# A routed feed-forward kernel: a split wait for an expert's weights, and other places for eight high parts and the chunk loads behind them

## The chip, the cores and the metric

The kernel runs on one core of a Trainium2 chip. The metric is the device time of one execution in microseconds (us); lower is better. The engines are TensorE (PE, with its weight loads as PEld), VectorE (DVE), ScalarE (ACT), GpSimd (POOL) and SyncE (SP). Each runs its own list of instructions in order, and they wait for each other through semaphores.

## The reference

Inputs are 1024 rows of 256 float32 values and the weights. Each row goes through two blocks, and each block adds its output to the row.

```python
x = x + xattn(layernorm(x))      # 4 token-id classes, each with its own 256x256 matrix
x = x + ffn(layernorm(x))
def ffn(x):
    base_y = silu_mul(x @ base_gate_up) @ base_down          # H=256, I=512
    probs = softmax(x @ gate_w)                              # 8 experts
    w, idx = top_k(probs, 2); w = w / w.sum()
    for e in range(8):
        y = silu_mul(x @ expert_gate_up[e]) @ expert_down[e]
        out = out + comb[:, e:e+1] * y                       # comb: w at the two chosen experts
    return out + base_y
```

With the reference's inputs 271, 268, 246, 255, 244, 236, 244 and 284 of the 2048 routed rows go to the eight experts (worked out from the reference).

## The kernel before, in words

All products are done in three passes over split operands: a value is the sum of a *high part* (rounded to PE's format) and a *low part* (the rest), and PE adds low x high, high x low and high x high.

**Weights.** The weights of the feed-forward block come as *chunks* of 128x1024 values, three to a set: two for the up product (gate and up together), one for the down product. Set 0 is the shared network, sets 1 to 8 are the experts, so chunk h belongs to set h // 3. A chunk is loaded into one of four raw buffers, then its high part `w_hi` is written (by ACT in `high_chunk`, L539, or by POOL in `high_part`, L430), then its low part `w_lo` (DVE for chunks 0 and 1, POOL in `low_part`, L441, for all others, in order of h). The semaphore `w_los` counts POOL's low parts, so "`w_los` at k" means that chunks up to k + 1 are complete. Six sets have a place of their own; experts 6 to 8 (chunks 18 to 26) take the places of experts 1 to 3, and POOL waits for the end of those experts' tiles (`f_dn`) before it overwrites them. Chunks 18 to 26 get both parts from POOL. Chunks up to 17 are loaded by SP (`load_chunk`, L309), later ones by POOL (`load_late`, L488); a load waits until the low part of the chunk four before it, which used the same raw buffer, is written.

**Tiles.** After the first block and the routing, PE runs 31 tiles of 128 rows: six shared ones (t = 0 to 5), 23 routed ones (t = 6 to 28, n = t - 6 from 0), two more shared ones. Routed tiles are sorted by expert: with the counts above the experts have 3, 3, 2, 2, 2, 2, 2 and 3 tiles, so expert 7 begins with n=14 and expert 8 with n=16; n=19 to 22 hold no rows and are computed all the same. For a routed tile PE does, in this order (`routed`): the up products of tile t into `ps_up`, the transposes of the rows of tile t+1 into `ps_xT`, the down products of tile t-1 into `ps_dn`, the transposes of the activated values of tile t into `ps_at`. ACT and DVE follow with the parts of these (`fx_high`, `fa_high`, `fx_low`, `fa_low`), SiLU (`gate`) and the gating (`f_gated`); ACT's `evict` copies the finished tile to `y_out`.

**Queues.** SP works in order: for each routed tile a row load (`load_x`, L334), a row store (`store_y`, L339) that waits for the eviction, and in the first tiles a chunk load. ACT's list has the high parts of chunks 10 to 17 between the routed tiles. After the last expert POOL gathers the stored rows (L520), DVE mixes them into the rows (`mix`, L1083) and POOL scatters the result to the output (L526).

Of the kernel before, what the change touches and what calls it, by code (L numbers as in the profile page):

```python
# [20 lines left out]
def xattn_moe_ffn(nc, x, token_ids, ctx_w, gate_w, base_gate_up, base_down, expert_gate_up, expert_down, out):  # L21
# [15 lines left out]
    NCH = 3  # L37
# [3 lines left out]
    RAW = 4  # L41
# [6 lines left out]
    RT_TILES = TOPK * NT + E - 1  # L48
# [6 lines left out]
    T_R0, T_R1 = LEAD, LEAD + RT_TILES  # L55
# [19 lines left out]
    with ExitStack() as ctx:  # L75
# [150 lines left out]
        DVE_CH = 2  # L226
# [69 lines left out]
        def _(sp):  # L296
# [5 lines left out]
            def load_chunk(h):  # L302
                if h == 2:
                    sp.wait_ge(c_T, KC)
                if RAW <= h < RAW + DVE_CH:
                    sp.wait_ge(w_los_dve, h - RAW + 1)
                if h >= RAW + DVE_CH:
                    sp.wait_ge(w_los, h - RAW - DVE_CH + 1)
                sp.dma_start(raw_slot(h), chunk_src(h)).then_inc(ld_raw[h], 16)  # L309
# [22 lines left out]
            def load_x(n):  # L332
                row = sp.value_load(tab_row[0:1, ds(n, 1)], min_val=0, max_val=DUMMY * P)
                sp.dma_start(x_in, xs[ds(row, P), :]).then_inc(f_in, 16)  # L334

            def store_y(n):
                sp.wait_ge(f_y, n + 1)
                to = sp.value_load(tab_dst[0:1, ds(n, 1)], min_val=0, max_val=RT_TILES * P)
                sp.dma_start(ys[ds(to, P), :], y_out).then_inc(f_yst, 16)  # L339
# [8 lines left out]
            sp.wait_ge(st_zero, 16)  # L348
            sp.wait_ge(t_to, 1)

            def step(n):
                sp.wait_ge(f_xT, n + 3)
                load_x(n + 3)
                store_y(n)

            for n in range(EARLY_CH - PAD_CH - RAW):
                step(n)
                load_chunk(PAD_CH + RAW + n)
            with sp.Fori(EARLY_CH - PAD_CH - RAW, RT_TILES - 3) as n:
                step(n)  # L360
            for n in range(RT_TILES - 3, RT_TILES):
                store_y(n)
# [168 lines left out]
        def _(act):  # L531
# [163 lines left out]
                fx_high(t + 1)  # L695
                evict(t - 1, t - (T_R0 + 1), first=isinstance(t, int) and t == T_R0 + 1)

            WITH_CH = EARLY_CH - PAD_CH
            CH_BY_TILE = [1, 2, 2, 1, 1, 1]
            assert sum(CH_BY_TILE) == WITH_CH  # L700
            for n, count in enumerate(CH_BY_TILE):
                routed(T_R0 + 1 + n)
                for h in range(PAD_CH + sum(CH_BY_TILE[:n]), PAD_CH + sum(CH_BY_TILE[:n]) + count):
                    high_chunk(h)
            EXP_AT = T_R0 + 10
            with act.Fori(T_R0 + 1 + len(CH_BY_TILE), EXP_AT) as t:
# [433 lines left out]
        def _(pe):  # L1140
# [141 lines left out]
            def fx_turn(t):  # L1282
                n = moved_tile(t)
                if isinstance(t, int) and t >= T_R1:
                    src = xa[:, LEAD + t - T_R1, :]
                else:
                    pe.wait_ge(f_in, (n + 1) * 16)
                    src = x_in
                turn(ps_xT, src, KC).then_inc(f_xT, 1)

            def f_up_cols(t, col, halves=range(2)):

                if isinstance(t, int) and t < LEAD:
                    pair, c = x2_cols(t)
                    q = next(q for q in range(NP) if mains_to[q] > t)
                    pe.wait_ge(r_xh, q)
                    ready = (r_xl, q)
                else:
                    pair, c = (xT_hi, xT_lo), 0
                    n = moved_tile(t)  # L1300
                    pe.wait_ge(f_xh, n + 1)
                    ready = (f_xl, n + 1)
                for half in halves:
                    at = lambda k: col + (k * GU + half * HALF)
                    product(ps_up[:, half * HALF:(half + 1) * HALF], lambda k: cols(pair, c + k * P),
                            lambda k: (w_hi[:, ds(at(k), HALF)], w_lo[:, ds(at(k), HALF)]), KC, *ready).then_inc(f_up, 1)

            def f_down(t, col, *free):
                pe.wait_ge(f_ah, t + 1)
                pe.wait_ge(*free)  # L1310
                at = lambda k: col + (KC * GU + k * D)
                product(ps_dn[:, 0:D], lambda k: cols((aT_hi, aT_lo), k * P),
                        lambda k: (w_hi[:, ds(at(k), D)], w_lo[:, ds(at(k), D)]), FC, f_al, t + 1).then_inc(f_dn, 1)
# [80 lines left out]
            def expert(reg):  # L1394
                return pe.snap(reg, min_val=1, max_val=E)

            def first_col(e1):
                return ((e1 + (RING - 1)) % RING + 1) * WCOLS

            def routed(t, n, dn_col, free, last=False):  # L1400
                e1 = expert(nxt_reg)
                pe.wait_ge(w_los, e1 * NCH + (NCH - DVE_CH))
                f_up_cols(t, pe.snap(first_col(e1)))
                if dn_col is None:
                    dn_col = pe.snap(first_col(expert(now_reg)))
                pe.reg_mov(now_reg, e1)
                if not last:
                    load_expert(n + 1)
                fx_turn(t + 1)
                if free is not None:  # L1410
                    f_down(t - 1, dn_col, *free)
                f_turn(t)
# [6 lines left out]
            routed(T_R1 - 1, RT_TILES - 1, None, (f_y, RT_TILES - 2), last=True)  # L1419
            f_up_cols(T_R1, 0)  # L1420
            fx_turn(T_R1 + 1)
            f_down(T_R1 - 1, pe.snap(first_col(expert(now_reg))), f_y, RT_TILES - 1)
            f_turn(T_R1)
            for t in range(T_R1 + 1, T_ALL):
                f_up_cols(t, 0)
# [31 lines left out]
```

## Time and profile before

| | |
|---|---|
| median of 3 runs | 235.12 us (234.06 to 235.61) |
| the profiled execution | 235.0 us, of which the span of the trace is 232.4 us |
| PE, busy share of the span | 87% |
| POOL | 68% |
| DVE | 49% |
| ACT | 42% |
| HBM traffic | 134 GB/s over the span |

The span is what the trace covers; the time of the execution also has what lies around it. Busy shares are means over stages of very different kinds, so the tables by stage and the waits say more than they do.

### The profile page before, as it was taken

The page shows a single profiled execution, that of the slowest core. Times are in us where ns is not written, and L with a number is a line of the kernel's source. Part 1 is how long each engine was busy: PE and PEld are TensorE (multiplying, and loading weights), DVE is VectorE, ACT ScalarE, POOL GpSimd, SP SyncE. Part 2 cuts the span into 40 slices and gives each one's busy share as a digit, 9 for nine tenths or more (in the row PEclk, how much of TensorE's full clock was granted, in tenths as well). Part 3 has the DMA queues.
Part 4 walks back from the last instruction along what each step waited for, and adds up shares of the span by engine and source line. Part 5 has one row for each costly group of instructions (what it writes and reads, how often), then busy time and mean ns, then how long its engine had stood idle before and what let it go on. Part 6 is the DMA issues. An engine that isn't in the chain of part 4 may idle for free.

```text
span 232.4 us, 4656 instructions
## 1 busy us (share of the span) xinstructions
PE 203.2 (87%) x1252; PEld 171.1 (74%) x1253; DVE 112.7 (49%) x311; ACT 97.6 (42%) x189; POOL 157.3 (68%) x135
## 2 busy tenths in 40 slices
PE   7796798999999888999999999975949999999930
PEld 2365587798898757879888988864847988889720
DVE  4776958866775832432333423340331444334870
ACT  2785353566442203566663383430321343433300
POOL 5487992983877596458768998999980047571660
PEclk9999999999999999999999999997985999999975
DMA  5987247022223636346665444441110125442220
GB/s 160 351 306 225 60 170 250 11 82 93 90 107 133 216 115 229 133 141 222 232 217 183 124 146 135 143 134 38 45 45 0 45 85 163 136 135 71 90 90 23
DMA packets 19323, 31.22 MB, mean 134 GB/s; under 512 B 2640, under 2 KB 14416, under 8 KB 19312
## 3 DMA queue, kind: packets, MB, share of 16 engines
q1 hardware_dynamic: 14480, 18.49, 24.4%
q0 software_dynamic: 3840, 11.67, 15.4%
q10 hardware_dynamic: 992, 0.93, 1.3%
q8 instruction: 6, 0.10, 0.2%
q14 instruction: 5, 0.04, 0.1%
HBM read 22.82 MB, written 8.26 MB: 134 GB/s over the span
## 4 chain that ended last, share of the span: by engine, by line
PE 37%; POOL 29%; issue 11%; DVE 10%; DMA 5%; ACT 2%; ACTq 1%; POOLq 1%; SPq 1%; DVEq 0%
PE ps_up L1154 20%; PE ps_dn L1154 11%; POOL w_lo L441 9%; POOL w_hi L430 9%; POOL raw L520 3%; PE ps_at L1145 3%; POOL out_dram L526 2%; POOL xres L409 2%; DMA xres<-in_x_dram,row_no 2%; PE ps_xT L1145 2%; DVE w_lo L727 1%; POOL io L409 1%; POOL raw L488 1%; DMA io<-rows_in 1%; DMA rows_done<-io 1%
## 5 line engine op out<-in xcount | busy, mean ns | idle before, releaser
L441 POOL TENSOR_TENSOR w_lo<-raw,w_hi 128x1024 fp32r<-128x1024 f32 x25 | 60.3, 2420 | 14.5 <-ACT w_hi L539 10.7
L1154 PE MATMUL ps_up<-w_lo,xT_hi 128*128 (+2 forms) x126 | 41.9, 415 | 10.2 <-POOL w_lo L441 7.0
L727 DVE TENSOR_TENSOR aT_lo<-ps_at,aT_hi 128x512 fp32r<-128x512 f32 (+1 forms) x37 | 25.2, 682 | 46.3 <-ACT aT_hi L539 46.2
L952 DVE TENSOR_TENSOR hid<-hid,ps_up 128x512 f32<-128x512 f32 x31 | 21.3, 687 | 45.0 <-PE ps_up L1154 43.7
L1154 PE MATMUL ps_up<-w_hi,xT_lo 128*128 (+2 forms) x126 | 38.2, 385 | 0.2 <-DVE xT_lo L727 0.2
L1154 PE MATMUL ps_up<-w_hi,xT_hi 128*128 (+2 forms) x126 | 38.1, 384 | 0.0
L1154 PEld LDWEIGHTS ps_up<-w_lo,xT_hi 128*128 128x128 f32 x126 | 22.3, 198 | 15.4 <-issue 12.7
L430 POOL TENSOR_TENSOR w_hi<-raw,zeros 128x1024 fp32r<-128x1024 f32 x13 | 31.2, 2402 | 0.5 <-PE ps_dn L1154 0.3
L623 ACT ACTIVATE hid<-ps_up 128x512 f32<-128x512 f32 x31 | 18.5, 598 | 30.5 <-PE ps_up L1154 30.5
L520 POOL DMA_INDIRECT raw<-rows_done,slots x16 | 15.2, 951 | 21.3 <-issue 19.4
L539 ACT ACTIVATE aT_hi<-ps_at 128x512 fp32r<-128x512 f32 (+1 forms) x37 | 21.8, 589 | 16.9 <-PE ps_at L1145 16.7
L1154 PE MATMUL ps_dn<-w_lo,aT_hi 128*128 (+1 forms) x146 | 27.0, 302 | 1.4 <-ACT aT_hi L539 1.4
L1154 PEld LDWEIGHTS ps_up<-w_hi,xT_lo 128*128 128x128 f32 x126 | 23.9, 196 | 4.9 <-DVE xT_lo L727 0.4
L1154 PEld LDWEIGHTS ps_up<-w_hi,xT_hi 128*128 128x128 f32 x126 | 23.8, 195 | 4.7
L1154 PE MATMUL ps_dn<-w_hi,aT_lo 128*128 (+1 forms) x146 | 24.6, 285 | 1.3 <-DVE aT_lo L727 1.1
L1145 PE MATMUL ps_at<-ident,hid 128*128 128x128 f32 x146 | 22.2, 274 | 3.8 <-DVE hid L859 2.4
L539 ACT ACTIVATE xT_hi<-ps_xT 128x256 fp32r<-128x256 f32 (+1 forms) x31 | 12.9, 417 | 27.3 <-PE ps_xT L1145 27.3
L1154 PE MATMUL ps_dn<-w_hi,aT_hi 128*128 (+1 forms) x146 | 24.4, 283 | 0.0
L1154 PEld LDWEIGHTS ps_dn<-w_lo,aT_hi 128*128 128x128 f32 x146 | 20.9, 192 | 2.6 <-ACT aT_hi L539 1.8
L1154 PEld LDWEIGHTS ps_dn<-w_hi,aT_lo 128*128 128x128 f32 x146 | 20.4, 191 | 1.9 <-DVE aT_lo L727 1.9
L453 POOL DMA_INDIRECT rows_in<-xa,slots x16 | 15.5, 971 | 8.2 <-issue 4.1
L1154 PEld LDWEIGHTS ps_dn<-w_hi,aT_hi 128*128 128x128 f32 x146 | 20.5, 191 | 0.0
(213 smaller groups left out, 277.6 us busy)
## 6 DMA issues: line engine op xcount, KB each, us to landing
raw<-_ffn_expert_gate_up_dram SPq DMA_DIRECT2D x10, 512.0 KB, 3.5
raw<-_ffn_expert_gate_up_dram POOLq DMA_DIRECT2D x6, 512.0 KB, 3.8
io<-rows_in SPq DMA_DIRECT2D x23, 128.0 KB, 2.0
rows_done<-io SPq DMA_DIRECT2D x23, 128.0 KB, 1.8
raw<-n_L_ffn_expert_down_dram SPq DMA_DIRECT2D x5, 512.0 KB, 3.6
raw<-n_L_ffn_expert_down_dram POOLq DMA_DIRECT2D x3, 512.0 KB, 3.9
raw<-in_ctx_dram SPq DMA_DIRECT2D x1, 1024.0 KB, 8.5
raw<-_L_ffn_base_gate_up_dram SPq DMA_DIRECT2D x2, 512.0 KB, 9.6
```

Source lines behind the costliest of these rows:

```text
L409: g.indirect_dma_start(out=dst, out_offset=None, in_=x_flat, in_offset=bass.IndirectOffsetOnAxis(ap=row_no[:, a:a + 1].bitcast(U32), axis= ...
L430: g.tensor_tensor(w_hi[:, w:w + CH].rearrange("p (f d) -> p f d", d=D), raw[:, (h % RAW) * CH:(h % RAW + 1) * CH].rearrange("p (f d) -> p ...
L441: g.tensor_tensor(w_lo[:, w:w + CH], raw[:, (h % RAW) * CH:(h % RAW + 1) * CH], w_hi[:, w:w + CH], ALU.subtract).then_inc(w_los, 1)
L453: g.indirect_dma_start(out=xs[:, :], in_=xa[:, i, :], in_offset=None, out_offset=bass.IndirectOffsetOnAxis(ap=slots[:, i, k:k + 1].bitcast ...
L520: g.indirect_dma_start(out=got[:, TOPK * i + k, :], out_offset=None, in_=ys[0:RT_TILES * P, :], in_offset=bass.IndirectOffsetOnAxis(ap=slo ...
L526: g.indirect_dma_start(out=flat_out, in_=xres[:, i, :], in_offset=None, out_offset=bass.IndirectOffsetOnAxis(ap=row_no[:, NX + i:NX + i + ...
L539: a.activation(out, src, ACT.Copy).then_inc(done, 1)
L623: a.activation(hid[:, 0:I], ps_up[:, 0:I], ACT.Silu).then_inc(f_silu, 1)
L727: v.tensor_tensor(out, src, hi, ALU.subtract).then_inc(done, 1)
L952: v.tensor_tensor(hid[:, 0:I], hid[:, 0:I], ps_up[:, I:GU], ALU.mult).then_inc(f_act, 1)
L1145: last = nc.tensor.transpose(dst[:, k * P:(k + 1) * P], src[:, k * P:(k + 1) * P], ident[:, :])
L1154: last = m(dst, lhs(k)[a], rhs(k)[b], start=(n == 0 and k == 0), stop=(n == len(parts) - 1 and k == ks - 1))
```

## The change

PE's wait for an expert's weights is split: up products wait for the first two chunks, and the third is waited for ahead of the expert's down products. On ACT the high part of chunk 10 moves ahead of the second routed tile, those of chunks 11 to 17 follow in the next four tiles. On SP the loads of chunks 14 to 17 stand ahead of the row store of their step, and the last two in one step.

```diff
@@ SP @@
-            def step(n):
+            def step(n, *chunks):
                 sp.wait_ge(f_xT, n + 3)
                 load_x(n + 3)
+                for h in chunks:
+                    load_chunk(h)
                 store_y(n)
 
-            for n in range(EARLY_CH - PAD_CH - RAW):
-                step(n)
-                load_chunk(PAD_CH + RAW + n)
-            with sp.Fori(EARLY_CH - PAD_CH - RAW, RT_TILES - 3) as n:
+            step(0, 14)
+            step(1, 15)
+            step(2, 16, 17)
+            with sp.Fori(3, RT_TILES - 3) as n:
                 step(n)
@@ ACT @@
-            WITH_CH = EARLY_CH - PAD_CH
-            CH_BY_TILE = [1, 2, 2, 1, 1, 1]
+            high_chunk(PAD_CH)
+            WITH_CH = EARLY_CH - PAD_CH - 1
+            CH_BY_TILE = [2, 2, 1, 2]
@@ PE @@
             def routed(t, n, dn_col, free, last=False):
                 e1 = expert(nxt_reg)
-                pe.wait_ge(w_los, e1 * NCH + (NCH - DVE_CH))
+
+                pe.wait_ge(w_los, e1 * NCH + (NCH - 1 - DVE_CH))
                 f_up_cols(t, pe.snap(first_col(e1)))
+                e0 = None
                 if dn_col is None:
-                    dn_col = pe.snap(first_col(expert(now_reg)))
+                    e0 = expert(now_reg)
+                    dn_col = pe.snap(first_col(e0))
+                    whole = pe.snap(e0 * NCH + (NCH - DVE_CH))
                 pe.reg_mov(now_reg, e1)
                 if not last:
                     load_expert(n + 1)
                 fx_turn(t + 1)
+                if e0 is not None:
+                    pe.wait_ge(w_los, whole)
                 if free is not None:
                     f_down(t - 1, dn_col, *free)
                 f_turn(t)
@@ PE, after the routed tiles @@
-            f_down(T_R1 - 1, pe.snap(first_col(expert(now_reg))), f_y, RT_TILES - 1)
+            e0 = expert(now_reg)
+            pe.wait_ge(w_los, e0 * NCH + (NCH - DVE_CH))
+            f_down(T_R1 - 1, pe.snap(first_col(e0)), f_y, RT_TILES - 1)
```

How the instructions stand on three engines, before and with the change:

ACT, from the SiLU of the first routed tile on (`w_hi<-raw` is the high part of the chunk whose `ld_raw` it waits for, `io<-ps_dn` is the eviction). Before:

```order
L623 ACTIVATE hid<-ps_up 128x512 [waits f_up]
L539 ACTIVATE xT_hi<-ps_xT 128x256 [waits f_xT]
L539 ACTIVATE aT_hi<-ps_at 128x512 [waits f_at]
L623 ACTIVATE hid<-ps_up 128x512 [waits f_up]
L539 ACTIVATE xT_hi<-ps_xT 128x256 [waits f_xT]
L633 ACTIVATE io<-ps_dn 128x256 [waits f_dn]
L539 ACTIVATE w_hi<-raw 128x1024 [waits ld_raw10]
L539 ACTIVATE aT_hi<-ps_at 128x512 [waits f_at]
```

With the change:

```order
L625 ACTIVATE hid<-ps_up 128x512 [waits f_up]
L541 ACTIVATE xT_hi<-ps_xT 128x256 [waits f_xT]
L541 ACTIVATE w_hi<-raw 128x1024 [waits ld_raw10]
L541 ACTIVATE aT_hi<-ps_at 128x512 [waits f_at]
L625 ACTIVATE hid<-ps_up 128x512 [waits f_up]
L541 ACTIVATE xT_hi<-ps_xT 128x256 [waits f_xT]
L635 ACTIVATE io<-ps_dn 128x256 [waits f_dn]
L541 ACTIVATE w_hi<-raw 128x1024 [waits ld_raw11]
L541 ACTIVATE w_hi<-raw 128x1024 [waits ld_raw12]
```

Chunk 10's high part now stands ahead of an `aT_hi`, an SiLU, an `xT_hi` and an eviction that it stood behind, and chunks 11 and 12 stand where chunk 10 stood.

SP, from the row load of n=3 on (`io<-rows_in` loads rows, `rows_done<-io` stores them, `raw` is a chunk). Added and removed rows of the first two steps:

```order
 L334 DMA io<-rows_in 128x256
+L309 DMA raw<-in_L_ffn_expert_down_dram 128x4x256 [waits w_los]
 L338 TENSOR_LOAD tab_dst [waits f_y]
 L338 ISA x2
 L339 ISA
 L339 DMA rows_done<-io 128x256
-L309 DMA raw<-in_L_ffn_expert_down_dram 128x4x256 [waits w_los]
 L333 TENSOR_LOAD tab_row [waits f_xT]
```

The load of chunk 14 moves past one row store, which now waits behind the load's own wait for `w_los`.

PE, in the loop over routed tiles, from the transposes of the next tile's rows to the first down product. Before:

```order
L1145 MATMUL ps_xT<-ident,io 128x128 [waits f_in]
L1145 MATMUL ps_xT<-ident,io 128x128
L1310 REGISTER_ALU [waits f_ah]
L1154 ISA [waits f_y]
L1154 REGISTER_ALU
L1154 MATMUL ps_dn<-w_lo,aT_hi 128x256
```

With the change:

```order
L1148 MATMUL ps_xT<-ident,io 128x128 [waits f_in]
L1148 MATMUL ps_xT<-ident,io 128x128
L1418 ISA
L1313 REGISTER_ALU [waits f_ah,w_los]
L1157 ISA [waits f_y]
L1157 REGISTER_ALU
L1157 MATMUL ps_dn<-w_lo,aT_hi 128x256
```

One register instruction is added, and an instruction that waited for `f_ah` waits for `w_los` too.

## Rows read from the trace of the kernel before

**Rows 1.** The page's chain that ended last: shares of the span by engine.
```profile
PE 37%; POOL 29%; issue 11%; DVE 10%; DMA 5%; ACT 2%; ACTq 1%; POOLq 1%; SPq 1%; DVEq 0%
```

**Rows 2.** PE's waits, 84 to 215 us: for whom, us, times, longest.
```profile
PE ps_up L1154 <- POOL w_lo L441: 7.0, 2, 4.1
```

**Rows 3.** Timeline of PE: start us, length, line, operation, [idle before].
```profile
90.18 0.71 PE L1154 MATMUL ps_up<-w_lo,xT_hi 128*128 x2
...
105.43 0.71 PE L1154 MATMUL ps_up<-w_lo,xT_hi 128*128 x2
...
134.60 0.71 PE L1154 MATMUL ps_up<-w_lo,xT_hi 128*128 x2
...
140.43 0.73 PE L1154 MATMUL ps_up<-w_lo,xT_hi 128*128 x2
...
159.33 1.22 PE L1154 MATMUL ps_up<-w_lo,xT_hi 128*128 x2 [4.11 <-POOL w_lo L441]
...
165.72 0.71 PE L1154 MATMUL ps_up<-w_lo,xT_hi 128*128 x2
...
173.73 1.22 PE L1154 MATMUL ps_up<-w_lo,xT_hi 128*128 x2 [2.91 <-POOL w_lo L441]
...
181.35 0.71 PE L1154 MATMUL ps_up<-w_lo,xT_hi 128*128 x2
...
186.20 0.71 PE L1154 MATMUL ps_up<-w_lo,xT_hi 128*128 x2
```

**Rows 4.** Stretches: length; busy PE, PEld, DVE, ACT, POOL; PEclk; DMA; GB/s.
```profile
159.40:164.00 4.60, 4.60 (x15) 3.70 (x16) 0.07 (x1) 0.60 (x1) 4.52 (x3) 0.65 0.00 0
...
173.80:180.00 6.20, 6.20 (x18) 4.94 (x19) 0.69 (x1) 0.92 (x2) 0.00 (x0) 0.52 0.00 0
```

**Rows 5.** Timeline of POOL, the low and high parts.
```profile
81.81 9.36 POOL L441 TENSOR_TENSOR w_lo<-raw,w_hi 128x1024 fp32r<-128x1024 f32 x4 [2.86 <-DVE back L1073]
96.30 2.40 POOL L441 TENSOR_TENSOR w_lo<-raw,w_hi 128x1024 fp32r<-128x1024 f32 x1 [5.13 <-ACT w_hi L539]
...
124.09 0.54 POOL L488 DMA_DIRECT2D raw<-_ffn_expert_gate_up_dram  x1 [0.30 <-POOL w_lo L441]
124.89 2.39 POOL L430 TENSOR_TENSOR w_hi<-raw,zeros 128x1024 fp32r<-128x1024 f32 x1 [0.26 <-PE ps_dn L1154]
...
150.76 2.40 POOL L441 TENSOR_TENSOR w_lo<-raw,w_hi 128x1024 fp32r<-128x1024 f32 x1
...
166.26 2.40 POOL L441 TENSOR_TENSOR w_lo<-raw,w_hi 128x1024 fp32r<-128x1024 f32 x1
...
171.08 2.34 POOL L441 TENSOR_TENSOR w_lo<-raw,w_hi 128x1024 fp32r<-128x1024 f32 x1
```

**Rows 6.** PE's waits over the whole span: "issue" is no releaser in the trace.
```profile
PE ps_up L1154 <- issue: 1.5, 5, 0.8
```

**Rows 7.** The chain that ended last, in order of time: start, length, what.
```profile
186.45 2.75 PE ps_up L1154 x12
189.20 0.22 PE ps_xT L1145 x2
```

**Rows 8.** Timeline of ACT.
```profile
89.17 0.38 ACT L539 ACTIVATE xT_hi<-ps_xT 128x256 fp32r<-128x256 f32 x1 [1.01 <-PE ps_xT L1145]
90.46 0.60 ACT L539 ACTIVATE aT_hi<-ps_at 128x512 fp32r<-128x512 f32 x1 [0.91 <-PE ps_at L1145]
...
100.02 2.00 ACT L539 ACTIVATE w_hi<-raw 128x1024 fp32r<-128x1024 f32 x2
```

**Rows 9.** SP's timeline, the load of chunk 10; and the chain, a row load.
```profile
84.20 0.34 SPq L309 DMA_DIRECT2D raw<-_ffn_expert_gate_up_dram  x1
...
100.31 2.78 DMA io<-rows_in
```

**Rows 10.** Landing times of chunk loads (80 to 135 us), then of row stores.
```profile
DMA to landing us min/median/max: 3.2/3.9/5.2
...
DMA to landing us min/median/max: 1.8/2.2/3.6
```

**Rows 11.** Timeline of POOL, the first scatter to the output.
```profile
215.77 0.99 POOL L526 DMA_INDIRECT out_dram<-xres,row_no  x1 [5.83 <-DVE xres L1083]
```

More of the change, by code:

```diff
@@ L702, in _ @@
                 routed(T_R0 + 1 + n)
-                for h in range(PAD_CH + sum(CH_BY_TILE[:n]), PAD_CH + sum(CH_BY_TILE[:n]) + count):
+                for h in range(PAD_CH + 1 + sum(CH_BY_TILE[:n]), PAD_CH + 1 + sum(CH_BY_TILE[:n]) + count):
                     high_chunk(h)
```

## The prediction, made before the changed kernel was run

> **What bounds the kernel now.** I read the page first. Its chain of waits [rows 1] puts TensorE (PE) and GpSimd (POOL) far ahead of the rest, 37% and 29% of the span: the end is set by those two in turn. Then the waits of PE over the routed tiles [rows 2]: its `ps_up` products wait 7.0 us for POOL's low parts, in two waits, the longest 4.1 us. Then PE's timeline [rows 3], one row at the start of some tiles' first up products (n counts routed tiles from 0). Undisturbed, a tile takes 186.20 - 181.35 = 4.85 us. Against that pitch:
>
> - n=1 to n=4: 105.43 - 90.18 = 15.25, three tiles would be 14.55, so 0.70 lost;
> - n=4 to n=10: 29.17 against 29.10, 0.07 lost;
> - n=10 to n=11: 5.83, 0.98 lost (ACT loads the table for Exp there; the change does not touch it);
> - n=11 to n=14: 18.90 against 14.55, 4.35 lost, ended by `POOL w_lo`;
> - n=14 to n=15: 6.39, 1.54 lost, and n=16 to n=17: 7.62, 2.77 lost. Both follow the waits, and the granted clock there is 0.65 and 0.52 of full speed [rows 4]: part of these stretches ran at 1.2 GHz and not at 2.4;
> - n=15 to n=16: 8.01, 3.16 lost, again ended by `POOL w_lo`.
>
> So PE stands still or runs slowly for 0.70 + 4.35 + 1.54 + 3.16 + 2.77 = 12.52 us over work that the change touches.
>
> What is POOL late with? [rows 5] Chunk h is matrix h of the weights, three to an expert, and is needed by its expert's first tile. POOL makes the low parts in order of h. The row of four at 81.81 is chunks 6 to 9, until 91.17; chunk 10 starts at 96.30, after 5.13 us of idleness that ACT's high part ended. After chunk 17 POOL makes both parts of chunks 18 to 26, from 124.89 on, without a gap worth naming. Chunk 22's low ends at 153.16, 25's at 168.66, 26's at 173.42; PE starts n=16 right after that, at 173.73.
>
> **The change, part by part.**
>
> *Waits of PE.* The up products of expert 7 (n=14; e1=7) now need chunk 22 instead of 23, those of expert 8 (n=16) chunk 25 instead of 26. At POOL's old times alone n=14 finds 22 done (153.16 against 159.33 - 4.35 = 154.98). n=16 would find 25 done at 168.66 and start 0.31 later, as it now does after 26: at 168.97, 4.76 us earlier. The third chunk is waited for ahead of the down product, which PE runs a tile later: its `f_down` for n stands behind the up products of n+1. For n=14 that is some 8 us after its up products, when chunk 23, one chunk behind 22, is long done. The new wait costs one more register instruction and a wait for each of 22 tiles. The row nearest to its price is a gap on PE put down to "issue": 1.5 us in 5 places, 0.3 us each, of which 0.8 the longest [rows 6]. From below it is nothing: the loop already has register instructions that wait at the same place, and in the chain the transposes (0.22 us) follow the up products (2.75 us) at once [rows 7], and nothing but products fills the pitch of 4.85 us. I take 0, and 22 x 0.3 = 6.6 us for the far end.
>
> *High parts on ACT.* [rows 8] Chunk 10's moves from behind the first eviction (it ended at 96.3) to behind `xT_hi` of n=1, which ends at 89.17 + 0.38 = 89.55. ACT's next instruction started at 90.46 and the part takes 1.0 us (the pair: 2.00), so it fills an idle place and pushes the next by 0.1. Its data are there: issued at 84.20 [rows 9] and landed within 3.2 to 5.2 us [rows 10], by 89.4. The others move a tile up: 11 and 12 to 95.2, 13 and 14 to 100.0, 15 to 104.9, 16 and 17 to 109.7 (100.02 plus one and two pitches). Three tiles have a pair where two had; a pair costs PE at most the 0.07 us of [rows 3]'s second stretch, so 0.15 us for all.
>
> *Chunk loads on SP.* Loads 14 to 17 now stand ahead of the row store of their step, 17 a step earlier. What waits behind a load is that store, then the eviction two places on, then PE's down. Load 14 needs the low part of 10 (done at 93.6, below); the store behind it is due at 95.3. 15 needs 11 (98.7), store due 100.1; 16 and 17 need 12 and 13 (103.5), store due 105. None is late. In the old order load 14 waited for low part 10 until 98.7 and held up the next row load, issued at 100.31, which landed 2.78 us later [rows 9] and cost PE the 0.70 us. In the new order that row load goes out at about 98.9, lands by 101.7, and PE wants it at 90.18 + 2 x 4.85 + 2.75 = 102.6: the 0.70 comes back. Stores landed in 1.8 to 3.6 us [rows 10]; issued at about 106, the third is there by 109.6, when the eviction that needs it is due at 109.3.
>
 By it load 17, out at 104.5, is in by 109.7 at the row's 5.2 us, and the sum would be 0.4 us worse or a little more if all of it reached PE. The row load of 2.78 us, issued 1.6 us behind a chunk load, agrees in kind; I take nothing, since an eviction that is late by 0.4 us leaves PE's next down product, 2.5 us on, in time.
>
> *POOL.* With low parts of 2.40 us, late loads issued in 0.85 us (0.30 idle and 0.54 as in [rows 5]; 1.1 taken for a down chunk): 10 runs from 91.2 to 93.6; 11 waits for ACT until 96.3, to 98.7; 12 to 101.1; 13 to 103.5; 14 and its issue to 106.8; 15 to 110.1; 16 waits for ACT until 110.8, with its issue to 114.3; 17 with its issue to 117.5; chunk 18 starts at 117.8, where it started at 124.89. POOL is **7.1 us earlier** from there on. Chunk 18's old start is put down to `PE ps_dn`; but the issue ahead of it ended at 124.63 and reading the register takes the other 0.26. The true condition is the end of expert 1's tiles (271 of the reference's 2048 routed rows, so three tiles; past by 105), and later ones (six and eight tiles) are met by 120 and 129.
>
> *The sum.* Without the losses n=14 starts at 159.33 - 0.70 - 0.07 - 4.35 = 154.2; chunk 22 is ready at 146.1. n=16 starts at 163.9, chunk 25 lets it start at 168.97 - 7.1 = 161.9, **2.0 us ahead**, so 0 is left of either wait, and with them goes the slow clock. Chunk 26, ready at 166.3, is wanted at 163.9 + 4.85 + 2.97 = 171.7. Gain 12.52, less 0.15: **12.4 us**. What follows hangs on PE: gathers wait for the stored rows of n=15 and n=18, and the final scatters start after DVE's mix (215.77, [rows 11]), which stands behind the last products; POOL itself idles there. So the tail shifts as a whole. The profiled execution took 235.0 us, 2.6 more than its span and 0.1 under the median of 235.12: 235.0 - 12.4 = **222.6 us**.
>
> **The rivals.**
>
> *POOL is not freed by ACT* (it is held by PE, as the row at 124.89 says, or by loads): the chain from chunk 18 on keeps its old times. Then n=14 gains 4.35 + 1.54 but has to give it back at n=16, which starts at 168.97, 4.76 earlier than before, and pays the slow clock again: 235.0 - 4.8 = **230.2**. For it: the releaser named. Against: POOL's own issue ended only 0.26 us ahead of it, and the tile counts. With a shift between 0 and 5.1 us, from which on PE no longer waits, the time is 230.2 less the shift, down to 225, or to 223 where a short wait leaves the clock alone. 0.14, of it 0.04 for the whole 230.2.
>
> *ACT or SP stand in the first tiles*: a load lands later than the 5.2 us of [rows 10] and ACT waits for it in front of an `aT_hi` that PE needs. Slack is some 1 us each; loads one us over it at two places cost 2, and if PE then also cools, 1.5 to 2.8: **225 to 227**. Against: each load leaves 5.5 us or more before the part that needs it (15 at 99.4 for 104.9, the tightest). 0.05.
>
> *Slower: PE's queue.* The added register instructions stop PE from running ahead in all 22 tiles. At 0.3 us each 222.6 + 6.6 = 229.2; it decides the sign from 12.4 / 22 = 0.56 us each, and at the 0.8 of [rows 6] the time is 222.6 + 17.6 = **240.2**. Against: the loop's own waits, gapless. 0.03. The Trainium skill, "Perfetto Trace Analysis", Sequencer-only Instruction, says that the sequencer fetches its next instruction only after such a one's wait, execution and semaphore update, so by that rule each one that is added takes time of PE's queue, hidden or not.
>
> *Nothing is gained* because the tail has a time of its own (gathers, the row stores): **235**. Against: GpSimd's only idleness there ends with DVE. 0.02.
>
> **The numbers.** The forecast has 0.76. Its own range is 221.4 (the 0.98 of Exp gone too, and a few tenths) to 224. The 8-in-10 range goes on through shifts of POOL down to some 3 us and the second rival: **221.0 to 227.4**. One per cent is 2.35 us, about what a measurement of this kernel can tell from no change. Faster by more: 0.76 + 0.14 + 0.05 = 0.95; within: 0.02; slower: 0.03.
>
> **What the profile would show.** Right: no `POOL w_lo` among PE's waits over the routed tiles, the granted clock at 1.00 from n=1 to the last tile, chunk 18's high part starting near 117.8, POOL's low part of chunk 10 at 91.2 and not 96.3, n=17 starting at 169.0. The row load's wait of PE at n=3 gone. Wrong: chunk 18 near 124.9 (first rival), ACT's `w_hi` rows with idle time put down to `raw` (second), a pitch over 4.85 in every tile (third), or n=17 at 169 and the end not earlier (fourth). What would break it most cheaply is a shift of POOL under 5.1 us.

## The result, and the profile after the change

The changed kernel takes **225.4 us** (median of four runs, 225.24 to 225.52 but for one disturbed run of 229.59, which the ratio leaves out) against 235.37 us for the kernel before, taken beside it: a ratio of **0.959 [0.955, 0.964]**. The time lies inside 221.0 to 227.4 but 2.8 us over the 222.6 forecast. The profiled execution took 225.52 us, 9.5 less than the 235.0 of the one before, so some 2.9 of the 12.4 us that the change was to give did not come. Its span is 223.3 us, so 2.2 us lie around the span where 2.6 did before.

Three lines of the page: the span, the granted clock in 40 slices of 5.6 us, and the chain that ended last, which answers to [rows 1].

```profile
span 223.3 us, 4714 instructions
...
PEclk9999979999999999999999999999999999999996
...
PE 54%; DVE 12%; issue 10%; POOL 9%; ACT 6%; DMA 3%; ACTq 1%; SPq 1%; POOLq 1%; DVEq 0%
```

POOL's share of the chain fell from 29% to 9%, PE's rose from 37% to 54%: one engine bounds the routed part now, not two in turn. The clock shows no dip over the routed tiles. The one it has, a 7, stands in the sixth slice, ahead of everything that the change touches.

PE's waits from 84 to 215 us (for whom: us in total, times, longest), to be held against [rows 2]:

```profile
PE ps_dn L1157 <- ACT aT_hi L541: 1.4, 2, 0.7
PE ps_dn L1157 <- DVE aT_lo L730: 1.1, 1, 1.1
PE ps_at L1148 <- DVE hid L955: 1.1, 2, 0.6
PE ps_up L1157 <- ACT xT_hi L541: 0.8, 1, 0.8
```

The 7.0 us for `POOL w_lo` are gone, and none of what is left reaches 1.2 us in one place. PE's timeline, a row at the first up products of some tiles (n = 0, 1, 2, 3, 5, 6, 16 and 17) and the one down product that waited, as in [rows 3]:

```profile
87.35 0.72 PE L1157 MATMUL ps_up<-w_lo,xT_hi 128*128 x2 [0.76 <-ACT xT_hi L541]
...
91.63 0.71 PE L1157 MATMUL ps_up<-w_lo,xT_hi 128*128 x2
...
96.46 0.71 PE L1157 MATMUL ps_up<-w_lo,xT_hi 128*128 x2
...
101.92 0.71 PE L1157 MATMUL ps_up<-w_lo,xT_hi 128*128 x2
...
111.78 0.71 PE L1157 MATMUL ps_up<-w_lo,xT_hi 128*128 x2
...
115.73 0.76 PE L1157 MATMUL ps_dn<-w_lo,aT_hi 128*128 x4 [0.73 <-ACT aT_hi L541]
...
117.63 0.71 PE L1157 MATMUL ps_up<-w_lo,xT_hi 128*128 x2
...
167.43 0.71 PE L1157 MATMUL ps_up<-w_lo,xT_hi 128*128 x2
...
172.28 0.71 PE L1157 MATMUL ps_up<-w_lo,xT_hi 128*128 x2
```

n=16 and n=17 start without a wait and one pitch apart, 172.28 - 167.43 = 4.85, where the same stretch took 7.62 before. From n=17's start to the end of the span it is 51.0 us in both kernels (223.3 - 172.28; 232.4 - 181.35): the tail shifted as a whole. But n=17 starts at 172.28, not at the 169.0 forecast, and the early rows say where the 3.3 us went: n=0 starts at 87.35 and not at 85.88, n=2 to n=3 takes 5.46 and n=5 to n=6 takes 5.85.

POOL's timeline: low parts of chunks 6 to 10 and of 11 and 12, the low part of 16, the high part of chunk 18, the low parts of 25 and 26. It answers to [rows 5].

```profile
83.28 11.73 POOL L443 TENSOR_TENSOR w_lo<-raw,w_hi 128x1024 fp32r<-128x1024 f32 x5 [2.83 <-DVE back L1076]
97.72 4.74 POOL L443 TENSOR_TENSOR w_lo<-raw,w_hi 128x1024 fp32r<-128x1024 f32 x2 [2.71 <-ACT w_hi L541]
...
113.88 2.38 POOL L443 TENSOR_TENSOR w_lo<-raw,w_hi 128x1024 fp32r<-128x1024 f32 x1 [1.80 <-ACT w_hi L541]
...
120.86 2.39 POOL L432 TENSOR_TENSOR w_hi<-raw,zeros 128x1024 fp32r<-128x1024 f32 x1 [0.26 <-issue]
...
162.34 2.39 POOL L443 TENSOR_TENSOR w_lo<-raw,w_hi 128x1024 fp32r<-128x1024 f32 x1
...
167.18 2.40 POOL L443 TENSOR_TENSOR w_lo<-raw,w_hi 128x1024 fp32r<-128x1024 f32 x1
```

The row of four low parts is now a row of five: chunk 10's follows at once. Chunk 25 is complete at 162.34 + 2.39 = 164.73, 2.7 us ahead of n=16; chunk 26 ends only at 169.58, 2.15 us after n=16 began. So the split wait and POOL's lead are both in use there.

Last, the place of the longest new loss, n=5 to n=6: chunk loads 16 and 17 and the store of n=2 on SP's queue, POOL's load of chunk 18, the store in the chain of waits, and ACT's eviction of n=3 with the two high parts behind it.

```profile
106.29 0.43 SPq L309 DMA_DIRECT2D raw<-_ffn_expert_gate_up_dram  x1
106.77 0.43 SPq L309 DMA_DIRECT2D raw<-n_L_ffn_expert_down_dram  x1
107.95 0.35 SPq L339 DMA_DIRECT2D rows_done<-io  x1
...
108.23 0.55 POOL L490 DMA_DIRECT2D raw<-_ffn_expert_gate_up_dram  x1 [0.30 <-POOL w_lo L443]
...
107.95 4.43 DMA rows_done<-io
...
112.47 0.38 ACT L635 ACTIVATE io<-ps_dn 128x256 f32<-128x256 f32 x1 [1.90 <-DMA rows_done<-io]
112.75 2.00 ACT L541 ACTIVATE w_hi<-raw 128x1024 fp32r<-128x1024 f32 x2
```

A store of 128 KB took 4.43 us amid three chunk loads of 512 KB (the longest of [rows 10] took 3.6). ACT stood idle for 1.90 us, until the store had landed, ahead of the eviction that needs its buffer. Where nothing holds it (x8 below) that eviction begins 0.16 us ahead of PE's up products of n=5 (111.28 and 111.44); here that would be 111.62, so it began 0.85 us late. The pair of high parts behind it took another 2.00 us in front of the `aT_hi`, and PE's down product waited 0.73 us.

### The profile page after: what moved, and what is told of

Read it like the earlier page. It is cut to its first block, busy times and chain, and to the rows that moved or that the text cites. A ratio compares the mean times of both kernels' runs of the same rounds, so it can differ in the third digit from the quotient of the medians.

```text
span 223.3 us, 4714 instructions
## 1 busy us (share of the span) xinstructions
PE 200.6 (90%) x1252; PEld 169.4 (76%) x1253; DVE 112.1 (50%) x311; ACT 97.7 (44%) x189; POOL 157.4 (70%) x135
## 4 chain that ended last, share of the span: by engine, by line
PE 54%; DVE 12%; issue 10%; POOL 9%; ACT 6%; DMA 3%; ACTq 1%; SPq 1%; POOLq 1%; DVEq 0%
PE ps_up L1157 28%; PE ps_dn L1157 15%; PE ps_at L1148 4%; POOL raw L522 3%; DMA rows_done<-io 3%; POOL out_dram L528 3%; PE ps_xT L1148 2%; DVE w_lo L730 1%; POOL io L411 1%; DVE hid L955 1%; DVE aT_lo L730 1%; ACT aT_hi L541 1%; PE ps_rt L1261 1%; PE ps_dn L1199 1%; ACT w_hi L541 1%
## 5 line engine op out<-in xcount | busy, mean ns | idle before, releaser
L1157 PE MATMUL ps_up<-w_lo,xT_hi 128*128 (+2 forms) x126 | 39.9, 398 | 2.6 <-ACT xT_hi L541 1.5
L1157 PE MATMUL ps_up<-w_hi,xT_lo 128*128 (+2 forms) x126 | 37.2, 376 | 0.2 <-DVE xT_lo L730 0.2
L1157 PE MATMUL ps_up<-w_hi,xT_hi 128*128 (+2 forms) x126 | 37.0, 375 | 0.0
L1157 PEld LDWEIGHTS ps_up<-w_hi,xT_lo 128*128 128x128 f32 x126 | 23.1, 190 | 4.6 <-DVE xT_lo L730 0.4
L1157 PEld LDWEIGHTS ps_up<-w_hi,xT_hi 128*128 128x128 f32 x126 | 23.2, 190 | 4.3
L1157 PEld LDWEIGHTS ps_up<-w_lo,xT_hi 128*128 128x128 f32 x126 | 21.1, 189 | 6.7 <-issue 4.3
```

The costliest lines, as they stand in the source:

```text
L1157: last = m(dst, lhs(k)[a], rhs(k)[b], start=(n == 0 and k == 0), stop=(n == len(parts) - 1 and k == ks - 1))
```

## The experiments

All kernels of one group ran on one chip beside the kernel before, whose median was 233.94 us beside the first four, 234.02 us beside the next four and 234.62 us beside the last three. Ratios are against that. The ratios of x4, x5, x7 and x8 can't be told from the change's own (0.959); what is read in them is the pitches and transfers of one profile each.

### Each half alone

**x1_split_only**: the kernel before with PE's split wait alone.

```diff
-                pe.wait_ge(w_los, e1 * NCH + (NCH - DVE_CH))
+                pe.wait_ge(w_los, e1 * NCH + (NCH - 1 - DVE_CH))
...
+                    whole = pe.snap(e0 * NCH + (NCH - DVE_CH))
...
+                if e0 is not None:
+                    pe.wait_ge(w_los, whole)
```

> The kernel before with PE's split wait alone (ACT and SP as before). Theory: POOL keeps its old times, so n=14 no longer waits (chunk 22 is ready at 153.2, n=14 at 155.0), but n=16 still waits for chunk 25 until 169.0 and then runs at the slow clock, which costs 2.8 us again: about 4.8 us faster than before, 230.2 to 230.6 us. Rival, the split is the whole gain and the moves on ACT and SP do nothing: about 225.4 us. Rival, the split gives nothing without the moves: 235.4 us.

Measured 230.51 us (230.17 to 230.76), ratio 0.984 [0.978, 0.989]. PE's waits over the routed tiles, first row:

```profile
PE ps_up L1154 <- POOL w_lo L441: 3.9, 1, 3.9
```

n=13 to n=14 takes 4.84 us, so that wait is gone; at n=16 one of 3.9 us stands in place of 2.91, and n=16 to n=17 again takes 7.63. With POOL at its old times the first wait is given back at the second, as the first rival had it (230.2).

**x2_moves_only**: the change with the old wait on PE for all three chunks.

```diff
-                pe.wait_ge(w_los, e1 * NCH + (NCH - 1 - DVE_CH))
+                pe.wait_ge(w_los, e1 * NCH + (NCH - DVE_CH))
...
-                if e0 is not None:
-                    pe.wait_ge(w_los, whole)
```

> The changed kernel with PE's old wait for all three chunks (ACT and SP as changed). Theory: n=14 does not wait (chunk 23 is done at 155.1, n=14 is due at 157.7), n=16 waits for chunk 26 until 169.9 where it was due at 167.4: 2.5 us lost, and 0 to 2.8 more if PE's clock falls after that wait: 227.9 to 230.7 us. Rival, the moves are the whole gain: 225.4 us. Rival, the moves alone give nothing: 235.4 us.

Measured 227.72 us (226.31 to 228.52), ratio 0.971 [0.965, 0.978], just under the near end of what was expected. POOL's timeline at the high part of chunk 18, and PE's first wait:

```profile
118.75 2.39 POOL L432 TENSOR_TENSOR w_hi<-raw,zeros 128x1024 fp32r<-128x1024 f32 x1 [0.26 <-issue]
...
PE ps_up L1157 <- POOL w_lo L443: 2.5, 1, 2.5
```

POOL is 6.1 us earlier (118.75 for 124.89 [rows 5]), and still PE waits 2.5 us at n=16 for chunk 26. So neither half does it alone. The halves give 1.65% and 2.86%, the change 4.08%: about their sum.

**x3_loads_behind_stores**: the change with SP's order of before, one chunk load behind each store.

```diff
-            step(0, 14)
-            step(1, 15)
-            step(2, 16, 17)
+            for n in range(4):
+                step(n)
+                load_chunk(14 + n)
```

> The changed kernel with SP's list as before: loads 14 to 17 behind the row store of their step, one to a step. Theory: the row load of n=3 no longer has chunk 14 on its heels and the third store no longer stands behind two loads, which gives 0.6 + 1.0 us; but chunk 17 leaves SP only at 113.7 and lands at about 117.3, where ACT wants it at 112.7 to 113.7: ACT waits some 3.6 us ahead of an aT_hi, PE loses about that: 225.4 - 1.6 + 3.6, about 227.4 us, up to 230 if PE's clock falls. Rival, SP's order does not matter because ACT sets the pace: 225.4 us. Rival, the early loads are the whole harm in the first tiles: about 223.8 us.

Measured 230.11 us (229.69 to 230.31), ratio 0.981 [0.976, 0.987], 0.1 us past the far end of the expectation. PE's first wait, ACT's row in front of it, and the load in the chain of waits:

```profile
PE ps_dn L1157 <- ACT aT_hi L541: 5.2, 1, 5.2
...
117.20 1.06 ACT L541 ACTIVATE w_hi<-raw 128x1024 fp32r<-128x1024 f32 x1 [4.28 <-DMA raw<-n_L_ffn_expert_down_dram]
...
112.18 5.00 DMA raw<-n_L_ffn_expert_down_dram
```

Chunk 17's load goes out at 112.18, behind a store; ACT waits for it in front of an `aT_hi`, and n=5 to n=6 takes 11.77 us. This is the second rival's mechanism, in a kernel that lacks the move on SP: the earlier high parts need the earlier loads, and the 5.9 us that n=5 to n=6 takes beyond the change's 5.85 are more than the 4.7 us between the two kernels.

### The place at n=5: order on one queue, or a crowd on all

My first theory on the 1.00 us at n=5 was the order of SP's queue: the store lands late because it stands behind two loads. The rival was the crowd, three chunk loads in flight from two queues.

**x4_one_load_a_step**: load 17 and its high part one step later, so that a single chunk load stands ahead of each store.

```diff
-            step(2, 16, 17)
+            step(2, 16)
+            step(3, 17)
...
-            CH_BY_TILE = [2, 2, 1, 2]
+            CH_BY_TILE = [2, 2, 1, 1, 1]
```

> The changed kernel with one chunk load to a step, each still ahead of its store (14, 15, 16, 17 in steps 0 to 3), and the high part of chunk 17 a tile later (2, 2, 1, 1, 1 parts by tile). Theory: the third store, which took 4.4 us behind chunks 16 and 17 and held up the eviction and two high parts, lands in 2 to 3.6 us; n=5 to n=6 falls from 5.85 to about 4.9 us and the time to about 224.4 us. POOL's chunk 18 starts no later than 121. Rival, the store was not the cause: n=5 to n=6 stays at 5.8 us and the time at 225.4 us. The start of n=0, 87.35 in the changed kernel's profile and 85.88 in that of before, comes by the theory from the code ahead of the change, which is the same in all of these kernels, and will scatter between these two values from run to run; the rival is that the change itself delays it, and then it is near 87.3 wherever PE, ACT and SP are as changed and near 85.9 in x1_split_only.

Measured 224.71 us (224.56 to 225.19), ratio 0.960 [0.954, 0.965], and the theory missed: n=5 to n=6 takes 6.08 and n=6 to n=7 5.64. SP's row load of n=6 and load of chunk 17, POOL's loads of chunks 18 and 19, and the row loads in the chain:

```profile
109.04 0.35 SPq L334 DMA_DIRECT2D io<-rows_in  x1
109.43 0.61 SPq L309 DMA_DIRECT2D raw<-n_L_ffn_expert_down_dram  x1
...
106.35 0.56 POOL L491 DMA_DIRECT2D raw<-_ffn_expert_gate_up_dram  x1 [0.30 <-POOL w_lo L444]
109.63 0.55 POOL L491 DMA_DIRECT2D raw<-_ffn_expert_gate_up_dram  x1 [0.30 <-POOL w_lo L444]
...
109.04 4.43 DMA io<-rows_in
...
114.79 4.33 DMA io<-rows_in
```

The row load stands *ahead* of chunk 17's load on SP's queue and takes 4.43 us all the same, beside POOL's two loads. The second goes out 0.7 us behind a load of POOL's (114.12). Order on SP's queue does not explain the first; the transfers of the other queue beside it would. The second tells less, since chunk 17's load took 6.4 us here and was still on its way until 115.8. The profiled time is still 1.0 us under the change's, because n=0 starts at 85.81 and not at 87.35; from n=1 to n=17 it is slower (81.26 us against 80.65).

**x5_second_row_buffer**: the eviction of n=3 writes another slot, so it need not wait for the store of n=2; the order of the transfers stays.

```diff
+                two = isinstance(n, int) and n == 3
-                if not first:
+                if not first and not two:
                     act.wait_ge(f_yst, n * 16)
-                a.activation(y_out, ps_dn[:, 0:D], ACT.Copy).then_inc(f_y, 1)
+                a.activation(y_two if two else y_out, ps_dn[:, 0:D], ACT.Copy).then_inc(f_y, 1)
```

> The changed kernel, in which the eviction of n=3 goes to a second row buffer, so that it does not wait for the store of n=2 (which took 4.4 us in the changed kernel). Theory: the 1.0 us lost from n=5 to n=6 hangs on that store, through the eviction and the two high parts behind it on ACT; without the wait n=5 to n=6 takes 4.9 to 5.0 us and the time falls by about 0.9 to 224.5 us. Rival, the pair of high parts on ACT is what PE waits for: n=5 to n=6 stays at 5.8 us, 225.4 us.

Measured 224.16 us (223.64 to 224.3), ratio 0.958 [0.953, 0.964]; n=5 to n=6 takes 5.05 and n=1 to n=17 takes 79.57, 1.08 under the change's. That fits a loss that passes through the wait of the eviction for the store, but this run doesn't show it by itself: its store took only 3.8 us and landed at about the time when the eviction began (110.94), so there was hardly a wait to take away. The rows of the profiles with the wait in place show it. The eviction begins 0.0 us late in x9 (below), 0.24 in x7, 0.83 in x2, 0.85 in the change and 0.90 in x6, and n=5 to n=6 loses 0.15, 0.41, 0.91, 1.00 and 1.09: the lateness and some 0.1 to 0.2 for the pair of high parts behind it, which the 0.20 of x5 are too.

**x7_late_loads_two_later**: POOL issues each of its loads two low parts later.

```diff
+            LAG = 2
...
-                if h + RAW >= EARLY_CH:
-                    load_late(h + RAW)
+                if h + RAW - LAG >= EARLY_CH:
+                    load_late(h + RAW - LAG)
```

> The changed kernel in which POOL issues each of its own chunk loads (18 to 26) two chunks later, so that none of them is in flight with SP's loads of chunks 16 and 17. It tells apart why the store of n=2 took 4.4 us and a row load of x4_one_load_a_step 4.4 us. Theory, a crowd on the DMA engines: without POOL's load the store lands in about 3 us, n=5 to n=6 falls to about 5.0 us, and the 0.32 us at n=9 goes; 224.2 us or so. Rival, order on SP's own queue: the store stays at 4.4 us behind chunks 16 and 17, and n=5 to n=6 at 5.8 us; 225.4 us. If POOL then waits for chunk 18 by itself, it does so by under 1.5 us, which the 2.7 us that chunk 25 is ahead of n=16 cover.

Measured 224.81 us (224.03 to 226.29), ratio 0.960 [0.955, 0.966]. n=5 to n=6 falls to 5.26, but n=2 to n=3 takes 6.00 and n=6 to n=7 5.43, and the sum from n=1 to n=17 is 81.52. At n=2 nothing was altered, so the time settles nothing. The store of n=2 says more (its start, and its landing time):

```profile
108.36 0.35 SPq L339 DMA_DIRECT2D rows_done<-io  x1
...
DMA to landing us min/median/max: 3.9/3.9/3.9
```

POOL's first load goes out at 116.05, so none of POOL's was in flight, and still the store took 3.9 us behind loads 16 and 17. That is nearer to the rival's 4.4 than to the 3 us of the theory.

**x8_one_load_and_late**: x4 and x7 together.

> x4_one_load_a_step with POOL's loads two chunks later. There a row load that was ahead of chunk 17 on SP's queue took 4.4 us, beside POOL's loads of chunks 18 and 19. Theory, the crowd: row loads and stores of n=3 to n=8 land in 3 us or less, no tile from n=4 to n=8 takes over 5.1 us, and the time is 223.2 us or so (x4's 224.7 less 1.2 and 0.8 at its n=5 and n=6, with some 0.4 for what stays). Rival: the row loads stay at 4.4 us, 224.7 us.

Measured 224.31 us (223.65 to 225.27), ratio 0.960 [0.954, 0.966]. n=5 to n=6 takes 4.84, n=6 to n=7 5.20, n=1 to n=17 79.39. Landing times of row loads between 92 and 125 us, of this kernel:

```profile
DMA to landing us min/median/max: 1.9/2.7/3.5
```

In x4 the longest of that stretch is 4.4, and the longest store 5.0 against 3.7 here. The two kernels differ in POOL's lag alone: SP's order is the same, POOL issues nothing between 104 and 115 us, and the loss at n=5 is gone. So in x4 the crowd with POOL's loads is the cause. For the store of n=2 four kernels can be set side by side: it took 4.43 us in the change (3.7 to 4.5 in the five other profiles with these loads), 3.9 in x4 with one load of SP's ahead and POOL's beside it, 3.9 in x7 with two of SP's ahead and none of POOL's, and 2.1 here (2.0 in x10 below). Either of the two is enough; only without both does the store land early. The 3.5 us are a row load at 115.48, right behind POOL's first load at 115.03, where n=6 to n=7 still loses 0.35. The time did not reach the 223.2 us expected; in the profile n=0 starts at 87.29, 1.48 us later than in x4.

### The pause for Exp, and the early clock

**x6_exp_early**: Exp and its table loads, which cost 0.98 us before and after the change, moved ahead of the first routed tile.

```diff
             fa_high(5)
+            act.wait_ge(r_gap, 1)
+            a.activation(egap[:, :], gap[:, :], ACT.Exp).then_inc(r_exp, 1)
             fx_high(LEAD)
```

> The changed kernel with ACT's Exp (and the two table loads of 1.28 us around it) moved from n=10 to the idle place of 3.6 us ahead of the first routed tile. Theory: the 0.98 us that n=10 to n=11 takes over the pitch is those table loads, and it goes: 4.85 us there and about 224.4 us. Rival, the place ahead of the first tile is on the path: n=0 starts up to 2.8 us later than its 85.8 to 87.4 so far, and the time is 225.4 or more.

Measured 223.52 us (222.97 to 224.13), ratio 0.955 [0.950, 0.961]; n=10 to n=11 takes 4.85 where it took 5.83. That pitch is as expected, and the time is 0.9 us under the 224.4 expected. n=5 to n=6 keeps its loss (5.94), as nothing there was altered.

**x9_early_fill**: eight filling products ahead of the first two attention turns, where PE idles just before the clock falls in the profile of the change.

```diff
+            warm(3, ps_x2)
             a_turn(0)
...
+            warm(5, ps_x2)
             a_turn(1)
```

> The changed kernel with eight more filling products on PE (three ahead of the first, five ahead of the second transposes of hid, in idle places of 1.06 and 1.37 us near 22 and 28 us). So far n=0 started at 85.8 to 86.0 in the four profiles in which the granted clock stayed at 1.00 from 28 to 37 us and at 86.7 to 87.4 in the six in which it fell there. Theory: that fall is what moves the start of n=0, and the idle places bring it about; filled, the clock stays at 1.00 and n=0 starts at 85.8 to 86.2 (a little later if the filling pushes the transposes), the time is 224.0 to 224.6 us. Rival: the fall comes without regard to these places; clock near 0.5 in 31 to 34 us again and 225.4 us.

Windows from 31 us on, whose columns are us, PE busy (instructions), granted clock, DMA share and GB/s. First the changed kernel, then this one:

```profile
31.00:34.00 3.00, 3.00 (x15) 0.53 0.54 186
```

```profile
31.00:34.00 3.00, 3.00 (x27) 1.00 0.53 178
```

The profile is as the theory had it: in the change 15 instructions take the window at a clock of 0.53, near the lower of the two levels (1.2 of 2.4 GHz), here 27 at 1.00, and n=0 starts at 86.19. The time is not: 225.26 us (223.49 to 226.12), ratio 0.963 [0.958, 0.968], against 224.0 to 224.6 expected.

**x11_change_again**: the changed kernel, unaltered, once more.

> The changed kernel itself, for a second profile. Theory: the start of n=0 is a matter of the run: 85.8 or 87.4, with the granted clock of 31 to 34 us at 1.00 or near 0.5; the pitches that were over 4.85 us for the DMA queues (5.46 at n=2, 5.85 at n=5, 5.17 at n=9) vary by some tenths, that at n=5 stays near 5.8; the time is 224.3 to 225.6 us. Rival: the late start belongs to the kernel, 87.3 again.

Measured 225.87 us (225.22 to 226.2), ratio 0.964 [0.959, 0.968]. The same window, and PE's longest wait over the routed tiles:

```profile
31.00:34.00 3.00, 3.00 (x26) 1.00 0.53 181
...
PE ps_xT L1148 <- DMA io<-rows_in: 1.3, 2, 1.0
```

Here the clock is 1.00 from 28 to 37 us without any filling and n=0 starts at 86.51: the fall belongs to a run, not to the kernel, and what x9 shows of the filling is undecided (x9 and x10, with the filling, keep 1.00; of the eleven profiles without it six fall). And the late transfers took more: n=2 to n=3 is 5.63, n=5 to n=6 6.49 and n=6 to n=7 5.76, with two row loads of 4.78 and 4.44 us, for the first of which PE waits at n=5. The loss at n=5 varies from run to run by about as much as its own size: the profiles of the change and of x2, x6, x9 and x11, which leave that place as it is, lose 1.00, 0.91, 1.09, 0.15 and 1.64.

**x10_together**: one load a step, POOL's loads two parts later, Exp early and the filling, in one kernel.

> What the runs so far favour, together: one chunk load a step on SP, POOL's loads two chunks later, Exp ahead of the first routed tile, and the filling products of x9_early_fill. Theory: n=1 to n=17 takes 79.4 us in x8_one_load_and_late, less 0.98 for Exp: 78.4 us, against 80.65 in the changed kernel; n=0 starts at 86.0; the time is 222.0 to 222.8 us. Rival, these gains do not add, because each frees what another then waits for: 223.5 us or more.

Measured **222.61 us** (222.4 to 223.16), ratio **0.951 [0.948, 0.954]**, under both kernels. n=5 to n=6 and n=10 to n=11 take 4.85, n=6 to n=7 5.19, and n=1 to n=17 takes 78.29 where 78.4 was expected; 16 undisturbed pitches would be 77.6. n=0 starts at 86.92, not at the 86.0 expected. Over the routed tiles the gains add up.

## Why the prediction came out as it did, point by point

**The direction and its mechanism held.** PE's two waits for POOL went, and the slow clock behind them, by the two means that were named: x1 and x2 each leave a wait at n=16, and only with both is there none. The first rival (POOL held by PE at chunk 18) falls: the high part of chunk 18 moved to 120.86, and its idle time is now put down to "issue" with the same 0.26 us, as the prediction read the old row.

**The added waits cost nothing in an undisturbed tile, and some 0.2 us where PE has waited for a row load.** Undisturbed tiles keep the pitch of 4.85 us. At n=3 the transposes of the kernel before and of x1 wait for a row load (they start at 103.13 and 103.25), and the first down product behind them starts so, first in the kernel before, then in x1:

```profile
103.53 0.76 PE L1154 MATMUL ps_dn<-w_lo,aT_hi 128*128 x4
...
103.85 0.76 PE L1154 MATMUL ps_dn<-w_lo,aT_hi 128*128 x4 [0.17 <-POOL w_lo L441]
```

That is 0.40 us behind the transposes without the split wait and 0.60 us with it, though the low parts that it waits for had long been written; the change, x4 and x11 take 0.56 to 0.59 in such places. By the Trainium skill, "Perfetto Trace Analysis", Sequencer-only Instruction, each such instruction takes time of PE's queue; x1 agrees, with these 0.20 us. The third rival, 0.3 us in all 22 tiles, falls, but the term that the prediction put at 0 is 0.2 in a few of them.

**POOL's shift came out smaller, at no cost.** Chunk 18 was forecast for 117.8 and came at 120.86. Nearly all of that is ACT's part of chunk 16, for which POOL idled 1.80 us and started at 113.88 instead of 110.8: 1.47 of it because n=0 was late, the rest by the losses up to the late eviction. Against n=0 POOL's shift is 4.03 + 1.47 = 5.5 us, not 7.1. PE was late for the same reasons, by 3.5 us at n=16 (167.43 for 163.9) and POOL by 2.8 at chunk 25 (164.73 for 161.9), so the lead was 2.7 us where 2.0 were forecast.

**The step that failed: SP's loads and the transfers beside them.** The prediction weighed the order of SP's queue, found a store 0.4 us late at most, and took nothing, because an eviction that late would leave PE's next down product in time. Measured are 1.00 us at n=5. The reason fails first: between the eviction and the `aT_hi` that PE needs stands the pair of high parts, and it leaves no room. With the eviction on time a pair alone cost 0.16 at n=3; with the eviction 0.85 us late the tile lost 1.00. The size was off too. The store landed at 112.38, 0.5 us behind load 17 (106.77 and 5.1 us), and in all seven profiles with this order it landed 0.3 to 0.6 us behind that load. What the prediction left out is the other queue: POOL's load of chunk 18, which the same change pulls to 108.23, right beside the store at 107.95, appears in POOL's working and not in SP's. The Trainium skill, "DMA: Bandwidth & Descriptors", Issuing engines are not separate DMA queues, states that transfers started by SP, ACT and GpSimd run on the same 16 DMA engines and interleave. The traces agree: x4's row load, ahead of the chunk load on its own queue, took 4.43 us, and with POOL's loads moved away (x8) the loss at n=5 was gone. How much of the change's own 4.43 us each queue made is not shown, since x7 has 3.9 without POOL's load.

**The second step that failed: the small terms of the first tiles.** The 0.70 us at n=3 came back: that row load went out at 100.63, landed 2.0 us later, ahead of PE, and n=3 to n=4 takes 5.01. But the row load before it, of n=3, which the prediction did not look at, now has load 14 right behind it (95.64 and 96.03) and took 3.7 us where it took 2.8 before. PE's weight load for the transposes waited 0.36 us for it, and n=2 to n=3 is 0.61 us over the pitch. A pair of high parts on ACT, of which the prediction put three at 0.15 us, costs more: 0.16 at n=3, and 0.22 at n=2 in x9 and x10, whose row load landed in 2.5 us. And n=8 to n=9 loses 0.32, for which POOL's load and the row load of n=9 are the rows:

```profile
126.02 0.55 POOL L490 DMA_DIRECT2D raw<-_ffn_expert_gate_up_dram  x1 [0.30 <-POOL w_lo L443]
...
126.53 0.35 SPq L334 DMA_DIRECT2D io<-rows_in  x1
```

That row load took 3.5 us and landed as PE came to the transposes (130.03). In x2, x5, x6 and x9 it took 3.4 to 3.6 and this tile lost 0.10 to 0.43; in the other eight it took 1.9 to 2.6 and the tile lost nothing. Together these are 0.61 + 0.16 + 1.00 + 0.32 = 2.09 us, where 0.15 was taken.

**What was not foreseen: n=0.** The sum took n=0's start for fixed. It came 1.47 us later, over code that the change leaves alone. About 0.6 us of it are there by PE's first routing product (4.52 us into the span, 3.90 before), and 0.84 us lie between this start and x11's (86.51), whose clock did not fall at 31 to 34 us. The profiles of the kernel before, x1, x2 and x4 start n=0 at 85.8 to 86.0, the others at 86.2 to 87.35; x11 is the same kernel as the change, and x2 and x4 have the moved parts and loads too. So the lateness does not come from the change. x3 has the second part alone: its first product stands at 3.93, its clock fell to 0.50 at 31 to 34 us, and n=0 starts at 86.67. Why PE's first products start later in some profiles stays open; they stand at 3.90 to 3.93 in the kernel before and in x1 to x4 (these four ran on one chip) and at 4.28 to 4.52 in the change and in x5 to x11 (on two others), so the lateness may go with the chip.

**The account**: 1.47 + (2.09 - 0.15) = 3.4 us against the 3.3 by which n=17 was late. Less the 0.4 us by which the time around the span was shorter, that is the 2.9 us by which the profiled execution missed 222.6. The second rival had named 225 to 227 and a wait of ACT ahead of an `aT_hi`; that is the place, but what landed late was the row store and not a chunk, and x3 shows the rival's own version. It deserved more than 0.05.

**The last stretch held**: the tail shifted rigidly, and the fourth rival falls.

## What to carry to other kernels

When a change pulls one engine's work forward, draw up the transfers in flight at each new moment from *all* queues together, since a small transfer that gates an in-order engine pays for the large ones beside it as for those ahead of it. And before a late step is put at nothing, list what stands between it and the product that needs it. A wait for a set of buffers may be split at the point of first use for nothing where the engine's queue runs ahead, and for 0.2 us here where it does not, but it pays only if the producer is moved as well: each half alone left a wait at the next use. And a forecast to a few tenths of a per cent needs more than one profile of the start, because a microsecond or more can come from differences between executions ahead of the change.

## What the runs showed of the hardware

- A transfer of 128 KB, whose median landing is 1.7 to 2.0 us in the profile after, took 4.3 to 4.8 us beside chunk loads of 512 KB: 4.43 in the change, 4.43 and 4.33 in x4 and 4.78 in x11 amid several from both queues, and 4.44 in x11 with one of POOL's issued 0.5 us ahead and SP's last one landed some 5 us before.
- In the thirteen profiles, from 80 to 150 us, a row load issued 0.4 to 0.7 us behind a chunk load of POOL's landed in 3.3 to 4.4 us (12 cases), and one issued at most 0.1 us behind it in 2.0 to 2.6 (8 cases).
- A store issued behind two chunk loads of SP's took 3.7 to 4.5 us in seven profiles and landed 0.3 to 0.6 us behind the second.
- The granted clock of PE fell to 0.53 between 31 and 34 us in the profile of the change and stayed at 1.00 in another run of the same kernel. In the 3 us ahead PE was busy for 1.81 us in the one and 1.82 us in the other, and its products there started within 0.02 us of each other, so what PE did in that stretch does not tell the two apart.
